# Side work of an attention band spread over its batches, and value windows loaded in pairs

### What is the reference?

```
x = x + attention(ln(x))                # q, k, v, o: 256x256; softmax over 49 neighbours
t = tokens(x)                           # 12544 tokens of 256
n = ln(t)
probs = softmax(n @ gate_w + gate_b);   top2_vals, top2_idx = top_k(probs, 2)
for each expert e:                      # 8 experts, hidden 512
    t += cw[:, e] * (gelu(n @ W1[e] + b1[e]) @ W2[e] + b2[e])
```

### What was edited?

In the attention phase: `xn2`, `pos` and the semaphores of the token stores get four slots in place of two. The ten window loads of a band are issued in five pairs, each behind a batch's scores: two pairs after the fifth and sixth batch of the band before, three after the first, second and third batch of the band itself. TensorE transposes the first norm's rows at the end of batch 5 in place of the start of batch 0 of the next band, and VectorE does that norm's steps four to five places earlier. The residual sum, the second norm's statistics and the bias of the values move back by two places. On GpSimd the four token stores of a band stand in batches 3, 4, 5 and 1 in place of two each in 3 and 4, and the first spreading of the queries in batch 0 in place of 1.

```diff
--- before.py
+++ after.py
@@ -141,8 +141,8 @@
         b1_sb = sb("b1_sb", [P, E, HC])
         b2_sb = sb("b2_sb", [P, E, C])
         w2_first = sb("w2_first", [P, 4, W2E])
-        xn2 = sb("xn2", [P, 2, 2, ROW])
-        pos = sb("pos", [P, 2, 4], mybir.dt.int32)
+        xn2 = sb("xn2", [P, 4, 2, ROW])
+        pos = sb("pos", [P, 4, 4], mybir.dt.int32)
         early = ExitStack()
         keep_sb = sb
 
@@ -276,7 +276,7 @@
         v_stored = [sem(f"v_stored{p}", 64 * NBANDS // 2) for p in range(2)]
         v_window_loaded = [sem(f"v_window_loaded{p}", 16 * KS * NBANDS // 2) for p in range(2)]
         x1_stored = [sem(f"x1_stored{p}", 16 * NBANDS // 2) for p in range(2)]
-        tokens_dispatched = [sem(f"tokens_dispatched{p}", 64 * NBANDS // 2) for p in range(2)]
+        tokens_dispatched = [sem(f"tokens_dispatched{p}", 64 * NBANDS // 4) for p in range(4)]
         scores_made = sem("scores_made", NBAT)
         maxima_made = sem("maxima_made", NBAT)
         exponentials_made = sem("exponentials_made", NBAT)
@@ -433,6 +433,13 @@
             def band_tokens(t, at):
                 return bass.AP(t.tensor, at, [[C, HT], [HT * C, 2], [1, C]])
 
+            def load_windows(b, group):
+                w_at = b.row(NB) * (PW * C)
+                for r in range(KS * group // 5, KS * (group + 1) // 5):
+                    sp.dma_start(v_win[KS * r:KS * r + KS, b.parity],
+                                 bass.AP(v_pad.tensor, w_at + r * PW * C, [[C, KS], [QS * C, NT], [1, C]])
+                                 ).then_inc(v_window_loaded[b.parity], 16)
+
             def body(j):
                 b = j.at(4)
                 if b.inside:
@@ -471,6 +478,11 @@
                     for count in due(x1_made, b.lin(1, 1), sp):
                         sp.wait_ge(x1_made, count)
                     sp.dma_start(band_tokens(out, b.lin(BT * C)), x1_sb[0:HT, b.parity]).then_inc(x1_stored[b.parity], 16)
+                if j.inside:
+                    for group in range(2, 5):
+                        for count in due(scores_made, j.lin(BATS, group - 1), sp):
+                            sp.wait_ge(scores_made, count)
+                        load_windows(j, group)
                 b = j.at(2)
                 if b.inside:
                     for count in due(v_kept, b.lin(1, 1), sp):
@@ -492,11 +504,10 @@
                         sp.wait_ge(v_stored[j.parity], count)
                     for count in due(values_weighted, j.lin(BATS), sp):
                         sp.wait_ge(values_weighted, count)
-                    w_at = b.row(NB) * (PW * C)
-                    for r in range(KS):
-                        sp.dma_start(v_win[KS * r:KS * r + KS, b.parity],
-                                     bass.AP(v_pad.tensor, w_at + r * PW * C, [[C, KS], [QS * C, NT], [1, C]])
-                                     ).then_inc(v_window_loaded[b.parity], 16)
+                    for group in range(2):
+                        for count in due(scores_made, j.lin(BATS, 5 + group), sp):
+                            sp.wait_ge(scores_made, count)
+                        load_windows(b, group)
 
             run(sp, body)
             for p in range(2):
@@ -509,7 +520,7 @@
                 load_second(e, late_weights_loaded)
 
             sp.wait_ge(table_steps, 1)
-            for p in range(2):
+            for p in range(4):
                 sp.wait_ge(tokens_dispatched[p], totals[id(tokens_dispatched[p])])
             for e in range(E):
                 end = nc.values_load(t_ci[0:1, e:e + 1], engines=[mybir.EngineType.SP], min_val=0, max_val=(E - 1) * NS + NTOK,
@@ -574,15 +585,6 @@
             def body(j):
                 for k in range(BATS):
                     n, o, g3 = j.at(2), j.at(-2), j.at(-3)
-                    if k == 0 and n.inside:
-                        for count in due(ln1_done, n.lin(2, 2)):
-                            pe.wait_ge(ln1_done, count)
-                        for count in due(ln2_turned_kept, j.lin(1, -2)):
-                            pe.wait_ge(ln2_turned_kept, count)
-                        for count in due(k_kept, n.lin(1)):
-                            pe.wait_ge(k_kept, count)
-                        turn(xn, ps_tr).then_inc(ln1_turned, 1)
-
                     if j.inside:
                         if k == 0:
                             for count in due(q_spread, j.lin(G, G)):
@@ -670,7 +672,7 @@
                             pe.wait_ge(ln2_done, count)
                         for count in due(ln1_turned_high, j.lin(1, 3)):
                             pe.wait_ge(ln1_turned_high, count)
-                        turn(xn2[:, o.parity], ps_tr).then_inc(ln2_turned, 1)
+                        turn(xn2[:, o.slot(4)], ps_tr).then_inc(ln2_turned, 1)
                     if k == 2 and n.inside:
                         for count in due(q_kept, n.lin(1, 1)):
                             pe.wait_ge(q_kept, count)
@@ -703,6 +705,15 @@
                                 mm = pe.matmul(ps_vy[0:HT, h, :], heads, wo[w][:, g, :],
                                                start=(at == 0), stop=(at == len(parts) - 1))
                         mm.then_inc(attention_projected, 1)
+                    n3 = j.at(3)
+                    if k == 5 and n3.inside:
+                        for count in due(ln1_done, n3.lin(2, 2)):
+                            pe.wait_ge(ln1_done, count)
+                        for count in due(ln2_turned_kept, j.lin(1, -1)):
+                            pe.wait_ge(ln2_turned_kept, count)
+                        for count in due(k_kept, n3.lin(1)):
+                            pe.wait_ge(k_kept, count)
+                        turn(xn, ps_tr).then_inc(ln1_turned, 1)
 
             run(pe, body)
             pe.wait_ge(table_steps, TAB_STEPS)
@@ -796,7 +807,7 @@
                 dve.tensor_tensor(w[1][:], w_raw[:, at], w[0][:].bitcast(F32), ALU.subtract).then_inc(projection_weights_low, 1)
 
 
-            dve.tensor_copy(xn2[0:HT, 1, :, C + E], num_sb[0:HT, :]).then_inc(first_numbers_set, 1)
+            dve.tensor_copy(xn2[0:HT, 3, :, C + E], num_sb[0:HT, :]).then_inc(first_numbers_set, 1)
             dve.wait_ge(first_numbers_set, 1)
 
             def stats(src, st, done):
@@ -829,7 +840,7 @@
                     for count in due(v_made, n2.lin(1)):
                         dve.wait_ge(v_made, count)
                     dve.tensor_tensor(x_hl[1][:], ps_qk[:], x_hl[0][:].bitcast(F32), ALU.subtract).then_inc(ln1_turned_low, 1)
-                if at == 1 and o.inside:
+                if at == 3 and o.inside:
                     for count in due(attention_projected, o.lin(1, 1)):
                         dve.wait_ge(attention_projected, count)
                     for count in due(residual_biased, o.lin(1, 1)):
@@ -838,15 +849,15 @@
                         dve.wait_ge(x1_stored[o.parity], count)
                     dve.tensor_tensor(x1_sb[0:HT, o.parity], ps_vy[0:HT], x_res[0:HT, o.parity],
                                       ALU.add).then_inc(x1_made, 1)
-                if at == 3 and o.inside:
+                if at == 5 and o.inside:
                     for count in due(x1_made, o.lin(1, 1)):
                         dve.wait_ge(x1_made, count)
                     stats(x1_sb[:, o.parity], st2, ln2_stats)
-                if at == 4 and o.inside:
+                if at == 6 and o.inside:
                     aggregate(st2, ln2_stats, mv2, ln2_moments, o)
-                if at == 5 and o.inside:
+                if at == 7 and o.inside:
                     variance(mv2, ln2_moments, ve2, 1e-5, ln2_variance, o)
-                if at == 11 and n2.inside:
+                if at == 13 and n2.inside:
                     for count in due(v_made, n2.lin(1, 1)):
                         dve.wait_ge(v_made, count)
                     for count in due(v_stored[n2.parity], n2.turn(64)):
@@ -857,24 +868,24 @@
                     h = at - 9
                     for count in due(ln2_scale, o.lin(1, 1)):
                         dve.wait_ge(ln2_scale, count)
-                    for count in due(tokens_dispatched[o.parity], o.turn(64)):
-                        dve.wait_ge(tokens_dispatched[o.parity], count)
-                    normalise(xn2[0:HT, o.parity, h, 0:C], x1_sb[0:HT, o.parity, h, :], mv2, rs2, h, ln2_done)
-                if at == 13 and n3.inside:
+                    for count in due(tokens_dispatched[o.slot(4)], o.turn(64, ring=4)):
+                        dve.wait_ge(tokens_dispatched[o.slot(4)], count)
+                    normalise(xn2[0:HT, o.slot(4), h, 0:C], x1_sb[0:HT, o.parity, h, :], mv2, rs2, h, ln2_done)
+                if at == 8 and n3.inside:
                     for count in due(x_loaded[n3.parity], n3.turn(16, 16)):
                         dve.wait_ge(x_loaded[n3.parity], count)
                     stats(x_in[:, n3.parity], st1, ln1_stats)
-                if at == 14 and n3.inside:
+                if at == 11 and n3.inside:
```

(33 more changed lines are left out.)

### Where does the old version spend its time?

How to read it: one execution, slowest core, us unless ns; L and a number is a source line. 1 busy time by engine, 2 the same in 40 slices (tenths; PEclk the granted TensorE clock), 3 DMA queues, 4 the chain that set the end, 5 groups by cost and what they waited for, 6 DMA issues and landing times.

```text
span 2063.5 us, 71635 instructions
## 1 busy us (share of the span) xinstructions
PE 1789.7 (87%) x25216; PEld 1542.5 (75%) x25217; DVE 1100.1 (53%) x4030; ACT 924.4 (45%) x3389; POOL 1126.7 (55%) x1166
## 2 busy tenths in 40 slices
PE   2678888989889888888888797299999999999996
PEld 2467777767777677677677676289999999999996
DVE  3245665657666556555555554544454444544443
ACT  1334444545454445444444444244444444444443
POOL 0344666656666566655565565544555555555554
PEclk8677999999999999988988897599999999999998
DMA  2686776777676667776676765567777777777774
GB/s 86 111 126 130 134 142 133 151 131 147 134 145 136 127 137 141 138 124 119 130 129 124 135 123 108 157 154 155 159 163 162 158 159 161 164 161 157 159 164 80
DMA packets 248061, 286.59 MB, mean 139 GB/s; under 512 B 23961, under 2 KB 212697, under 8 KB 247536
## 3 DMA queue, kind: packets, MB, share of 16 engines
q1 hardware_dynamic: 206528, 228.02, 51.8%
q0 software_dynamic: 41280, 55.11, 17.7%
HBM read 200.36 MB, written 85.19 MB: 138 GB/s over the span
## 4 chain that ended last, share of the span: by engine, by line
DMA 35%; PE 23%; issue 19%; POOL 8%; DVE 7%; SPq 6%; ACT 1%; POOLq 1%; DVEq 0%; ACTq 0%
DMA out<-f_y,f_id 20%; DMA v_win<-v_pad 8%; DMA slots<-xn,pos 5%; PE ps_s L603 4%; PE ps_o L629 3%; PE ps_vy L703 3%; PE ps_qk L564 3%; PE ps_vy L663 3%; POOL out L1280 2%; DMA v_pad<-v_sb 2%; PE ps_t L613 2%; PE ps_vy L687 2%; SPq L497 2%; PE ps_qk L571 2%; POOL slots L1247 2%
## 5 line engine op out<-in xcount | busy, mean ns | idle before, releaser
L1280 POOL DMA_INDIRECT out<-f_y,f_id x212 | 344.7, 1626 | 351.1 <-DMA out<-f_y,f_id 283.4
L1208 POOL TENSOR_TENSOR s_sb<-s_sb,rs 128x300 f32<-128x300 f32 x336 | 194.9, 580 | 454.4 <-DVE rs L969 450.2
L1083 ACT ACTIVATE s_sb<-ps_s,mx 128x100 f32<-128x100 f32 x784 | 264.3, 347 | 328.6 <-DVE mx L957 323.7
L730 PE MATMUL pf_h<-f_xT,f_w 128*128 128x256 f32 x1696 | 384.9, 380 | 3.9 <-DMA f_w<-in_W 2.5
L730 PEld LDWEIGHTS pf_h<-f_xT,f_w 128*128 128x128 f32 x1696 | 314.7, 190 | 43.6 <-DMA f_w<-in_W 2.9
L629 PEld LDWEIGHTS ps_o<-pT,v_win 100*32 100x32 f32 x12544 | 151.1, 118 | 209.6 <-issue 133.9
L629 PE MATMUL ps_o<-pT,v_win 100*32 100x16 f32 x12544 | 184.5, 190 | 134.2 <-issue 42.3
L1041 DVE CAST f_hh<-f_h 128x512 fp32r<-128x512 f32 x212 | 106.3, 501 | 314.0 <-ACT f_h L1170 312.0
L1170 ACT ACTIVATE f_h<-pf_h,b_sb 128x256 f32<-128x256 f32 x424 | 178.0, 471 | 183.7 <-PE pf_h L730 102.4
L1247 POOL DMA_INDIRECT slots<-xn,pos x224 | 221.0, 987 | 58.1 <-issue 52.9
L757 PE MATMUL pf_y<-w_hi,f_hh 128*128 x848 | 244.1, 288 | 0.2 <-DVE f_t L1059 0.2
(11 more groups left out here) (134 smaller groups left out, 3734.9 us busy)
## 6 DMA issues: line engine op xcount, KB each, us to landing
v_win<-v_pad SPq DMA_DIRECT2D x560, 140.0 KB
f_w<-in_W SPq DMA_DIRECT2D x106, 512.0 KB, 4.1
f_x<-slots SPq DMA_DIRECT2D x106, 272.0 KB, 3.0
x_in<-in_x SPq DMA_DIRECT2D x56, 224.0 KB
v_pad<-v_sb SPq DMA_DIRECT2D x224, 56.0 KB
x_res<-in_x SPq DMA_DIRECT2D x56, 224.0 KB
out<-x_sb SPq DMA_DIRECT2D x56, 224.0 KB
slots<-xn,pos POOLq DMA_INDIRECT x224
```

The lines of the kernel that those rows point to most:

```text
L730: mm = pe.matmul(pf_h[2 * n.parity + half][:, k, :], f_w1[:, n.slot(4), c, P * hc:P * hc + P], f_xT[:, n.parity, c, :], start=(c == 0), st ...
L1083: mm = act.activation(s_sb[:, kb, t, :], ps_s[kb % 2][:, t], ACT.Exp, bias=mx[:, kb, t:t + 1], accum_out=sm[:, kb, t:t + 1])
L1208: pool.tensor_tensor(s_sb[:, kb, 0:n, :], s_sb[:, kb, 0:n, :], rs[:, kb, 0:n].unsqueeze(2).broadcast_to([P, n, KK]), ALU.mult).then_inc(pr ...
L1280: pool.indirect_dma_start(out, bass.IndirectOffsetOnAxis(ap=f_id[:, i.slot(4), h, :], axis=0), f_y[:, i.parity, h, :], None, compute_op=AL ...
```

### What were the times without the change?

| what | value |
|---|---|
| median of 3 runs | 2047.64 us (2040.57 to 2060.72) |
| the profiled execution | 2065.29 us, span 2063.5 us |
| stretch 80 to 120 us | TensorE busy 35.70 of 40 us, granted clock 0.74 |
| stretch 200 to 1100 us | TensorE busy 787.66 of 900 us, clock 0.92, DMA share 0.71, 135 GB/s |
| stretch 300 to 320 us | TensorE busy 18.46 of 20 us, clock 1.00 |
| stretch 1360 to 2040 us (experts) | TensorE busy 680.00 of 680 us, clock 1.00 |
| in the chain of waits | a token store (`slots`) of 8.35 us at 648.51 us; a window load (`v_win`) of 15.29 us at 665.97 us |

### What happened to the run time?

The edit cost 5.8% of the run time.

The changed kernel takes 2168.77 us (median of 4 runs, 2152.2 to 2201.38), the kernel before 2044.11 us in the same comparison. It is slower by 5.8% (ratio 1.0576, 95% interval 1.0466 to 1.0687); the forecast was 1968 us.

The account below looks back on a forecast made before the run. TensorE was taken to set the attention phase's pace, with 3.1 us a band lost to idle time and slow clock. Saving about 87 us over 56 bands, cut to 80 for late windows, gave 2047.6 less 80, 1968 us, range 1895 to 2045.

Parts of the forecast that it names:

- its tail: Attention phase: windows land after first use, 1 us a band or more, 2105 us with nothing gained; slower by over 1%: 0.11.
- some 7 us until its first use: Attention phase: the last window pair goes out only after the third batch's scores, leaving some 7 us of slack.
- spread over the batches: Attention phase: the change spreads window loads and stores over the batches, where ten loads at once shared DMA engines with stores.
- about 45 us of idle time to go and 20 us from the clock, 1.6 us a band off: Attention phase: 65 of 900 us saved, 45 of 112 us idle plus 20 by clock; about 87 us for 56 bands.
- The change gives xn2 four slots, which removes the 87.3 us wait: Attention phase: VectorE waits 87.3 us for token stores before overwriting xn2; four slots remove that wait.
- The prediction's link from this wait to the value store and the windows: Attention phase: the value store and window loads stand behind VectorE's 87.3 us wait for token stores.
- forecast up from 0.92 to about 0.95: Attention phase: TensorE's granted clock rises from 0.92 to about 0.95, worth another 20 us of 900.
- The expert phase did not change: Expert phase, from 1360 us on: forecast not to change.
- The earlier turn of the first norm's rows: Attention phase: first norm's rows are turned half a batch after they are made, not in front of the scores.

### Why was the prediction wrong?

**The main cause, which the prediction had only as its tail.** The window loads come too late. The ten loads of a band used to leave in one burst just ahead of the band; after the change six of them leave within it, and its value products wait for them. With the loads in pairs and nothing else changed, the kernel took 1.038 times the time of before (interval 1.031 to 1.045), and TensorE's wait for windows was 69.2 us of 900 us in place of 11.7 us. The whole change is 1.058 times; with its loads put back at once it is 1.035 times. So this part is worth about 2 to 4 of the 5.8 points, the largest share that was measured, and not all of them. The prediction named this way to be slower, sized it at 1 us a band and gave it little chance.

**The step that failed first: "some 7 us until its first use" was taken as enough.** It is the time from the third batch's scores, which release the last pair, to the first value product. In a band of the changed kernel the scores were made at 848.93 us, the last load left at 849.48 us and landed 10.45 us later, at 859.92 us, and the value products started behind it, TensorE having stood idle for 0.81 us. The window wait went from 0.28 to 1.66 us a band. The loads weren't spread over the batches either: the six left together, 2.2 us from first issue to last, as the first four had stood behind a residual load and an output store, which waited for the residual sum, in a queue that works in order. How far that bunching lengthened the 10.45 us was not tried; the last pair could not have left earlier with its wait where it is. A landing time stood in the profile before, 15.29 us for a load of the burst of ten, and wasn't put against the 7 us.

**The sum: about 45 us of idle time to go and 20 us from the clock, 1.6 us a band off.** The band grew instead, from 21.3 to 24.0 us: TensorE's idle time from 2.7 to 3.9 us, its busy time from 18.7 to 20.1 us. Nothing that was taken away was a large wait of TensorE's, and two waits of TensorE's grew, for windows and for turned probabilities.

**"The change gives xn2 four slots, which removes the 87.3 us wait": right on the wait, wrong on its worth.** The wait went to nothing. Done alone, it made the kernel 1.2% slower (interval 0.5 to 1.8%), not faster. It was a wait of VectorE, not of TensorE. It also went to nothing with the loads in pairs and two slots kept, and to 13.5 us with two slots and only a query spreading moved, two kernels with longer bands: it was slack that shrinks when the band takes longer. With four slots alone the norm behind it ran beside GpSimd's query spreading and took 1.07 us in place of 0.61 us. The prediction's link from this wait to the value store and the windows was argued from the order of the program; no row of TensorE's waits bore it out.

**A cost that the prediction did not see: GpSimd holds VectorE.** The first query spreading (1.68 us) was moved right behind the residual bias (1.28 us). A softmax weight multiply of 112x4 elements on VectorE went from 1.14 to 2.81 us in the mean, ending just when GpSimd ended; the batch's maxima stand behind it, and TensorE's wait for the turned probabilities went from 0.51 to 1.84 us a band. Moved alone, on the kernel before, the spreading cost 2.2% (interval 1.5 to 2.9%). In the changed kernel putting it back did not win this back but cost time, 1.074 in place of 1.058 times (the intervals just overlap), and with the window loads at once 1.055 in place of 1.035 times (they do not): where the change has the norm's steps, a variance sum of 112x2 elements then took up to 2.65 us instead. The Trainium skill, SBUF — State Buffer, "Who interferes with whom", says that a VectorE operation with both inputs in SBUF contends with a GpSimd operation that reads SBUF, through a port pair that the two engines share, and that one of them then blocks until the other is done. The trace agrees: the multiply has two inputs in SBUF, and the maxima, which are read from PSUM, kept their 0.39 to 0.40 us in all runs. The variance sum has one input; which mode it ran in, no row shows.

**The clock: forecast up from 0.92 to about 0.95, measured 0.86.** The prediction hung it on idle time going away, and idle time grew; the sign of this term followed the first error. TensorE was busy 20.1 us a band in place of 18.7 us with the same matmuls, about half of the 2.7 us lost per band. The Trainium skill, TensorE: Matmul & The Clock Gate, "HAM oscillation — how this bites in real kernels", tells of the array going back to the lower clock when it waits for DMA between bursts; the trace agrees as to the idle time, though this wait was for turned probabilities and not for a DMA: within 2 us of a wait of 1.93 us, matmuls of one shape went from 0.31 to 0.42 us, and the granted clock from 1.00 to 0.50.

**What was right.** The expert phase did not change (TensorE busy 650 of 650 us at clock 1.00 from 1500 to 2150 us). The earlier turn of the first norm's rows took away TensorE's wait for them, 7.0 us of the 900 us; that is 0.17 us a band, too little to show.

**What stays open.** Alone, the loads in pairs, the early spreading and the four slots cost 3.8, 2.2 and 1.2 points, 7.1 in all, where the whole change costs 5.8. They overlap, or a part that was never run alone wins something: the moved norm steps, the later residual sum and the spread token stores. With the window loads put back at once the change still costs 3.5 points. Leaving out GpSimd's residual bias there for 255 of 256 columns, which halves the wait for probabilities from 74.8 to 33.7 us, won nothing (1.043 times), as the wait for windows rose from 16.3 to 38.6 us. Putting VectorE's bias of the values back to where it was, so that their store and window loads start earlier, brought the ratio from 1.035 to 1.017, and with the residual bias cut from 1.043 to 1.011, but on another chip and with little change in TensorE's waits. That a late value bias is the second largest part is therefore a guess that the ratios favour, and not shown.

### What carries over to other kernels?

Before a load is moved closer to its use, put its landing time under load, from the trace, against the time from the event that now releases it to its first use; here 10.45 us stood against some 7 us. Look too at what stands ahead of it in its queue: four loads that were to be spaced left in one go, as they stood behind another wait. A small VectorE operation can take as long as the GpSimd operations beside it (2.8 us for 112x4 elements here), so steps of one engine are to be placed with a view of the other's timeline. A wait that is taken away is worth something only if it ends in the bounding engine's waits: here 87.3 us of VectorE's waits were worth less than nothing.

### What was not expected of the hardware?

VectorE was held not by one GpSimd operation but through two in a row. The multiply started at 822.42 us, GpSimd's residual bias ran from 822.31 us for 1.28 us and its query spreading from 823.55 us for 1.68 us, and the multiply ended at 825.25 us; it did not get in between the two. With the residual bias done for one column only (0.19 us) it took 1.72 us, about the length of the spreading alone. The profile counts all this as busy time of a 112x4 multiply, not as a wait: VectorE's busy time was 547 us of the 900 us before, for 42.2 bands, and 544 us after, for 37.5.

TensorE's stops at its own sequencer tend to be long where its other waits are short. Ahead of the value products they were 25.2 us before, 7.1 us after the change, 0.9 us with the loads in pairs alone, 40.3 us with four slots alone, and 42.8 us in the changed kernel with its loads at once, the value bias back and the residual bias done for one column. This looks as if part of the idle time that one fix takes away came back there; no run tested it, and what the stops are stays open.
